# Attention edge stage: four-slot rotation, y0 products on ScalarE, a narrower first message

**Trace summary.** The page is one execution under the profiler, slowest core; times in us unless marked ns, Lnnn a source line. Parts: engine busy times, 40 slices in busy tenths (PEclk is TensorE's granted clock), DMA queues, the critical chain, the costliest instruction groups (busy, mean ns, idle before and its releaser), DMA issues. The chain is left out here.

```text
span 6683.7 us, 115797 instructions
## 1 busy us (share of the span) xinstructions
PE 5262.3 (79%) x27971; PEld 3981.1 (60%) x27971; DVE 5127.3 (77%) x16105; ACT 2438.6 (36%) x7499; POOL 3693.2 (55%) x3603
## 2 busy tenths in 40 slices
PE   2767676649999788886888888888888846688886
PEld 2544444435555655555788887888788845555555
DVE  5866666628888399985888888888888867679996
ACT  0111111128998433333333333333333322233332
POOL 0277777756776277771544444454454413257773
PEclk9999999999999799997888888888888866689998
DMA  4133333325556244452332333332232434434444
GB/s 190 45 98 92 92 96 89 97 71 130 132 132 128 67 111 112 111 105 75 83 78 76 76 78 79 75 78 77 78 79 75 69 85 118 108 89 112 113 112 82
DMA packets 542761, 633.98 MB, mean 95 GB/s; under 512 B 248790, under 2 KB 422646, under 8 KB 540390
## 3 DMA queue, kind: packets, MB, share of 16 engines
q0 software_dynamic: 160448, 283.14, 20.6%
q1 hardware_dynamic: 345382, 306.79, 15.4%
q10 hardware_dynamic: 36864, 43.27, 1.9%
HBM read 441.83 MB, written 199.61 MB: 96 GB/s over the span
## 5 line engine op out<-in xcount | busy, mean ns | idle before, releaser
L702 POOL DMA_INDIRECT l_nodes<-table,l_pay x1536 | 1523.0, 992 | 746.7 <-issue 405.0
L790 PE MATMUL pair<-l_msg,l_hot 128*128 128x384 f32 (+1 forms) x3072 | 1213.1, 540 | 180.4 <-DVE l_msg L860 154.2
L726 ACT ACTIVATE l_scaled<-l_nodes,l_pay 128x160 f32<-128x160 f32 x2560 | 858.1, 415 | 901.9 <-DMA l_nodes<-table,l_pay 680.8
L1392 POOL DMA_INDIRECT att_there<-table2s,att_pay x512 | 532.8, 1041 | 1034.4 <-DVE att_m L576 787.6
L790 PEld LDWEIGHTS pair<-l_msg,l_hot 128*128 128x128 f32 x3072 | 580.0, 199 | 615.1 <-issue 431.5
L443 PE MATMUL pair<-now,place_hot_t 26*128 26x128 f32 x1664 | 658.2, 497 | 0.0
L1410 ACT ACTIVATE att_m_t<-pair 96x128 f32<-96x128 f32 x1024 | 279.2, 273 | 954.1 <-PE pair L1486 954.1
L1392 POOL DMA_INDIRECT att_here<-table2d,att_pay x512 | 539.9, 1054 | 156.0 <-issue 156.0
L524 POOL DMA_INDIRECT sorted_s<-place_pay,sorted_row x416 | 413.6, 994 | 310.5 <-issue 310.5
L1486 PE MATMUL pair<-ident,att_m 128*128 128x128 f32 x3072 | 555.1, 298 | 0.0
L423 ACT ACTIVATE now<-pair 26x128 f32<-26x128 f32 x832 | 222.2, 267 | 889.9 <-PE pair L441 888.6
(11 more groups left out here) (340 smaller groups left out, 11454.3 us busy)
## 6 DMA issues: line engine op xcount, KB each, us to landing
krow<-keyrow SPq DMA_DIRECT2D x104, 512.0 KB, 5.3
agg<-l_acc SPq DMA_DIRECT2D x256, 192.0 KB
value<-att_value ACTq DMA_DIRECT2D x128, 320.0 KB
sum_value<-value SPq DMA_DIRECT2D x128, 320.0 KB
agg<-l_acc SPq DMA_DIRECT2D x128, 240.0 KB
l_nodes<-table,l_pay POOLq DMA_INDIRECT x1536
sorted_s<-fill SPq DMA_DIRECT2D x8, 2208.0 KB
l_pay<-sorted_s SPq DMA_DIRECT2D x128, 138.0 KB
```

What stands on the lines that cost most here:

```text
L702: pool.indirect_dma_start(out=nodes[b][:, g, :], out_offset=None, in_=table, in_offset=bass.IndirectOffsetOnAxis(ap=pay[b][:, g, 1:2].bitc ...
L726: act.activation(scaled[j.mod(2)][:, g, i, :], nodes[b][:, g, :], ACT.Copy, scale=y).then_inc(scaled_made, 1)
L790: mm = pe.matmul(sum_ps[j.mod(2)], hot[j.mod(2)][:, g, :], msg[j.mod(2)][:, g, :], start=(g == 0), stop=(g == G - 1))
L1392: pool.indirect_dma_start(out=rows[:, g, :], out_offset=None, in_=table, in_offset=bass.IndirectOffsetOnAxis(ap=pay[b][:, g, at:at + 1].bi ...
```

**Timings so far.**

| what | value |
|---|---|
| time, median of 3 runs | 6686.49 us |
| profiled execution, its own time | 6685.52 us |
| span of that execution in the trace | 6683.7 us |
| busy share of the span | PE 79%, PEld 60%, DVE 77%, ACT 36%, POOL 55% |
| first and last weight load of `att_m_t` | 3191.2 and 5352.8 us |
| busy in 4000 to 4500 us | PE 433.90, DVE 421.15, ACT 189.08, POOL 245.11 us |
| mean granted TensorE clock of 4000 to 4500 us | 0.88 |

**Computes.**

```python
def _cg_tp(s, v, y0, y1, w_ss, w_sv, w_vs, w_vv0, w_vv1):
    out_s = concatenate([w_ss * s * y0[:, None], w_vv0 * (einsum('eci,ei->ec', v, y1) / SQRT3)], axis=-1)
    out_v = concatenate([(w_sv * s)[:, :, None] * y1[:, None, :],
                         w_vs[..., None] * v * y0[:, None, None],
                         w_vv1[..., None] * (cross(v, y1[:, None, :]) / SQRT2)], axis=1)
    return (out_s, out_v)
```

**Patch.**

- The stage is written on `turns`: each engine runs `step(j)` slot by slot, with a loop body of four slots. Step j holds work of several slots: on TensorE the turn of the edge rows of slot j+2, the eight units of `m1` of slot j and `m2` of slot j-1 in one pipeline, and the radial matmuls of slot j+2 ahead of the last mix. Scratch is doubled and the edge rows are held four deep.
- `m1` has 352 columns for each edge and not 480: the `w1 * s` part is kept once (64 columns) and is multiplied by y1 after the mixing. A group of `m1` takes three transposes, and its mixing takes four matmuls with 96, 64, 64 and 128 rows.
- The products with y0 move from VectorE to ScalarE as copies with a scale for each partition, one to a group, placed between ScalarE's copies of the turned groups. The copy of `lin` moves to ScalarE too, with a new copy `vec_a`.
- The dot and cross products start from one outer product `pairs` of 3 by 96 for each edge; the wrapped components (`WRAP`, and the copies `y5`, `vv[3:5]`, and `wrap` in the node stage) go, so a table row is 160 floats and not 224.
- The stores of logits and values go to the SyncE queue.

The new code, cut:

```diff
-    tab_w = WRAP if layer == 1 else D
+    tab_w = D
...
-            def wrap(g):
-                tiles = slice(g * GT, (g + 1) * GT)
-                dve.wait_ge(table_out, 2 * GT * (g + 1))
-                for n in range(2):
-                    dve.tensor_copy(out[n][:, tiles, D:], out[n][:, tiles, CS:CS + 2 * CV]).then_inc(cells, 1)
...
+        pay = [sb(f"pay{b}", [P, G, WD]) for b in range(4)]
+        here, there, feat, scaled = (two(n, [P, G, D]) for n in ("here", "there", "feat", "scaled"))
+        m1, m2 = two("m1", [P, G, 352]), two("m2", [P, G, 480])
+        pairs1, pairs2 = two("pairs1", [P, G, 3, 96]), two("pairs2", [P, G, 3, 96])
...
+        PRODUCT, GATE, LOGIT, M2 = 11, 3, 4, 7
         w_ps = s.pair[0][:, :].rearrange("p (g c) -> p g c", g=G)
         m_ps = [s.bank[4], s.bank[5]]
         mix_ps = s.pair[3][:, :].rearrange("p (g c) -> p g c", g=G)
+        value_ps = [s.bank[2 + g // 2][:, D * (g % 2):D * (g % 2 + 1)] for g in range(G)]
+        turn_ps = s.bank[2][:, 320:448]
+        a_ps = s.bank[3][:, 320:448].rearrange("p (g c) -> p g c", g=G)
...
+        y_of = lambda j: pay[j.mod(4)][:, :, 3:6]
+        y0_of = lambda j, g: pay[j.mod(4)][:, g, 2:3]
...
+            def gather(j):
+                b = j.mod(2)
+                past(pool, feat_made, j - 2)
...
+            def copy_m(j, g):
+                past(act, m_turned, j - 1, G, g + 1)
+                act.activation(m_t[g % 2][0:96, 0:P], m_ps[g % 2][0:96, 0:P], ACT.Copy).then_inc(m_copied, 1)
+                act.activation(m_t[g % 2][:, P:3 * P], m_ps[g % 2][:, P:3 * P], ACT.Copy).then_inc(m_copied, 1)
+
+            def copy_m2(j, g):
+                past(act, m2_turned, j - 1, G, g + 1)
+                act.activation(m_t[g % 2][0:96, 0:P], m_ps[g % 2][0:96, 0:P], ACT.Copy).then_inc(m2_copied, 1)
+                act.activation(m_t[g % 2][:, P:], m_ps[g % 2][:, P:], ACT.Copy).then_inc(m2_copied, 1)
+
+            def take(j):
+                b = j.mod(2)
+                past(act, mixed, j)
+                act.activation(vec_a[b][:, :, :], a_ps, ACT.Copy).then_inc(taken, 1)
+                yield
+                act.activation(lin[b][:, :, :], mix_ps[:, :, 0:CS], ACT.Copy).then_inc(taken, 1)
+                yield
+                act.activation(sig[b][:, :, :], mix_ps[:, :, CS:CS + 96], ACT.Sigmoid).then_inc(taken, 1)
+                yield
+                past(act, m2_turned, j - 2, G)
+                past(act, taken, j, 3)
                 for g in range(G):
+                    act.activation(m2[b][:, g, 0:CS], sig[b][:, g, 0:CS], ACT.Copy, scale=y0_of(j, g)
+                                   ).then_inc(gate_scaled, 1)
+
+            def scale_vectors(j, chunks):
+                b = j.mod(2)
+                past(act, gate_steps, j, GATE)
+                for g in chunks:
+                    to = m2[b][:, g, 96:].rearrange("p (i c) -> p i c", i=3)[:, :, CS:CS + CV]
+                    act.activation(to, vv[b][:, g, :, :], ACT.Copy, scale=y0_of(j, g)).then_inc(vec_scaled, 1)
+
+            def copy_value(j):
+                b = j.mod(2)
+                past(act, mixed2, j)
+                if (j - 2).real():
+                    act.wait_ge(stored[b], Turn(j.n - b, j.r).times(16))
+                for h in range(2):
+                    act.activation(value[b][:, 2 * h:2 * h + 2, :],
+                                   s.bank[2 + h][:, 0:2 * D].rearrange("p (g c) -> p g c", g=2), ACT.Copy
+                                   ).then_inc(value_made, 1)
+
+            def scale_feat(j, chunks):
+                b = j.mod(2)
+                past(act, feat_made, j)
+                past(act, product_steps, j - 2, PRODUCT)
+                for g in chunks:
+                    act.activation(scaled[b][:, g, :], feat[b][:, g, :], ACT.Copy, scale=y0_of(j, g)
+                                   ).then_inc(scaled_made, 1)
+
+            def step(j):
+                if (j + 2).real():
+                    copy_attr(j + 2)
+                for g in range(G):
+                    if j.real():
+                        copy_m(j, g)
+                    if (j - 1).real() and g < 2:
+                        scale_vectors(j - 1, (2 * g, 2 * g + 1))
+                if (j + 2).real():
+                    scale_feat(j + 2, (0, 1))
+                parts = take(j) if j.real() else iter(())
+                for g in range(G):
+                    if (j - 1).real():
+                        copy_m2(j - 1, g)
+                    next(parts, None)
+                    if (j + 2).real() and g < 2:
+                        scale_feat(j + 2, (2 + g,))
+                if (j - 1).real():
+                    copy_value(j - 1)
+
+            turns(act, step, 2, 1)
...
+            def turn(j):
+                loaded(pe, j)
+                past(pe, w_made, j - 1)
+                past(pe, value_made, j - 4, 2)
                 settle(pe, passed)
+                pe.transpose(turn_ps, pay[j.mod(4)][:, :, :].rearrange("p g w -> p (g w)"), s.ident[:, :]
+                             ).then_inc(turned, 1)
+
+            def radial(j):
+                past(pe, at_copied, j)
+                past(pe, product_steps, j - 1, PRODUCT)
                 settle(pe, passed)
                 for g in range(G):
                     mm = pe.matmul(w_ps[:, g, 0:224], at_in[:, :], wt["rbf"][:, 224 * g:224 * (g + 1)], start=True,
                                    stop=True, skip_group_check=True)
+                mm.then_inc(w_made, 1)
+
+            def turn_first(j, g):
+                if g == 0:
+                    past(pe, product_steps, j, PRODUCT)
+                    settle(pe, passed)
+                pe.transpose(m_ps[g % 2][0:96, 0:P], m1[j.mod(2)][:, g, 0:96], s.ident[:, :])
+                for i in range(2):
+                    mm = pe.transpose(m_ps[g % 2][:, P * (i + 1):P * (i + 2)],
+                                      m1[j.mod(2)][:, g, 96 + P * i:96 + P * (i + 1)], s.ident[:, :])
+                mm.then_inc(m_turned, 1)
+
+            def mix_first(j, g):
+                mt = m_t[g % 2]
+                if g == 0:
+                    past(pe, gate_steps, j - 1, GATE)
+                    past(pe, value_made, j - 2, 2)
+                past(pe, m_copied, j - 1, 2 * G, 2 * g + 2)
+                settle(pe, passed)
+                pe.matmul(mix_ps[:, g, 0:D], mt[0:96, 0:P], wt["first_s"], start=True, stop=True, skip_group_check=True)
+                pe.matmul(a_ps[:, g, :], mt[0:64, P:2 * P], wt["first_v"][0:64, :], start=True, stop=True,
+                          skip_group_check=True)
+                pe.matmul(mix_ps[:, g, D:D + CV], mt[64:128, P:2 * P], wt["first_v"][64:128, :], start=True, stop=True,
+                          skip_group_check=True)
+                mm = pe.matmul(mix_ps[:, g, D + CV:D + 3 * CV], mt[:, 2 * P:3 * P], wt["first_bx"], start=True, stop=True,
+                               skip_group_check=True)
+                if g == G - 1:
+                    mm.then_inc(mixed, 1)
+
+            def turn_second(j, g):
+                if g == 0:
+                    past(pe, m2_steps, j, M2)
+                    past(pe, gate_scaled, j, G)
+                    past(pe, vec_scaled, j, G)
+                    settle(pe, passed)
+                pe.transpose(m_ps[g % 2][0:96, 0:P], m2[j.mod(2)][:, g, 0:96], s.ident[:, :])
                 for i in range(3):
+                    mm = pe.transpose(m_ps[g % 2][:, P * (i + 1):P * (i + 2)],
+                                      m2[j.mod(2)][:, g, 96 + P * i:96 + P * (i + 1)], s.ident[:, :])
+                mm.then_inc(m2_turned, 1)
+
+            def mix_second(j, g):
+                mt = m_t[g % 2]
+                if g == 0:
+                    past(pe, value_made, j - 1, 2)
+                if g == 2 and (j + 1).real():
+                    past(pe, taken, j, 3, 1)
+                past(pe, m2_copied, j - 1, 2 * G, 2 * g + 2)
+                settle(pe, passed)
...
+                if g == G - 1:
+                    mm.then_inc(mixed2, 1)
+
+            def step(j):
+                if (j + 2).real():
+                    turn(j + 2)
+                units = [(turn_first, mix_first, j, g) for g in range(G) if j.real()]
+                units += [(turn_second, mix_second, j - 1, g) for g in range(G) if (j - 1).real()]
+                for n, (turned_by, mixed_by, i, g) in enumerate(units):
+                    turned_by(i, g)
+                    if n > 0:
+                        before = units[n - 1]
+                        before[1](before[2], before[3])
+                if (j + 2).real():
+                    radial(j + 2)
+                if units:
+                    last = units[-1]
+                    last[1](last[2], last[3])
+
+            turns(pe, step, 2, 1)
...
+            def outer(st, pairs, v, j):
+
+                return st.did(dve.tensor_tensor(pairs, spread(v, 2, 3), spread(y_of(j), 3, 96), ALU.mult))
+
```

(182 more changed lines are left out.)

195 lines of the change are left out of this document (24 added, 171 removed).

**Forecast.** TensorE was taken to bind the attention stage; savings of 0.8, 1.5 and 0.5 us per slot, together 2.8 of 17.17, make 360 us over 128 slots. Forecast 6,330 us, 8 times in 10 between 6,190 and 6,520 us.

**Outcome.** New time over old: 1.1301, so slower.

The changed kernel takes 7560.58 us (median of 4 runs, 7543.82 to 7562.35), against 6686.57 us for the kernel before: a ratio of 1.1301, with a 95% interval of 1.1266 to 1.1336. It is slower by 874 us, and the time lies far above the forecast range of 6,190 to 6,520 us.

What follows compares the result with a forecast made beforehand.

Steps and rivals of the forecast that it cites:

- VectorE's wait for the gates: Attention stage before the change: VectorE waits 31.3 us in 400 for gates after the first mixing, read as TensorE binding.
- The wait for the turned edge rows: TensorE's stop for ScalarE's copy of the turned edge rows: gets a whole step of slack, saving 0.8 us per slot.
- The radial matmuls at full clock: Four radial matmuls per slot, 3.13 us at clock 0.53: no pause ahead any more, saving about 1.5 us per slot.
- The wait for the value copy that stays: TensorE's wait between the last mix and the next turn, 12.6 us in 400 before: claimed to stay.
- the way to no gain: ScalarE delays eight units by 0.4 us each, clock still falls in the remaining pause: 3.2 us return per slot, about 6,740 us.
- The four transposes: Four of a slot's 32 TensorE transposes, 0.12 us each, go away: saving 0.5 us per slot.
- ScalarE's copies: About 16 small scaled copies more per slot delay some transfers to TensorE: nothing in the sum, range widened upward.
- The sum: Attention stage: savings of 2.8 us from a slot of 17.17 us, 360 us over 128 slots.

**Why the prediction was wrong.**

**The main cause.** The change left TensorE at its lower clock for nearly the whole attention stage. Its granted clock from 4000 to 4500 us is 0.51, against 0.88 before, though it is busy for 95% of that time. A slot takes 23.91 us and not 17.03, and the stage is 862 us longer, which is the whole loss. The cause is the order of TensorE's work around the seam of two steps. There the radial group (the four radial matmuls of a slot) now comes ahead of the last mix, and a wait of about 1.0 us for the value copy follows right behind. With the radial group moved behind the last mix, two statements exchanged and no work added, the kernel took 6567.81 us at a clock of 0.88. With the order kept and six redundant transposes added in the wait at the start of each step, it took 6446.02 us at 0.96.

**What binds.** The prediction read TensorE as the binding engine, from what stopped it and from VectorE's wait for the gates. That was right, and more so after: VectorE fell from 84% to 45% busy and waits 13.3 us in a slot. Two counts were off without weight: VectorE went from 35 instructions a slot to 26, and not from 31, and ScalarE from 20 to 34, by 12 scaled copies and two others, where about 16 scaled copies were named.

**The wait for the turned edge rows, 0.8 us.** It is gone: in 400 us after the change no wait stands ahead of the radial matmuls.

**The radial matmuls at full clock, 1.5 us. This is the step that failed.** The prediction said they would run at full clock because no pause stands ahead of them. All 39 groups from 3600 to 4512 us take 3.33 us, half clock. The term was also too large, as it came from two groups of 3.19 and 3.13 us: of 53 groups of the kernel before, 8 took 1.75 us, 24 took 2.1 to 2.6 and 21 took 3.1 to 3.3, 2.62 in the mean, so that full clock could have won 0.9 us.

The prediction took the clock as something that TensorE has unless a pause takes it away. The trace of before already told more: from 3600 to 4200 us 30 of 35 groups ran with a low clock at least in part, and in all 30 the clock came up at the end of the group or within 3 us behind it. The units of the step came next and ran mostly at full clock. That the group brought the clock back is read from where the rises fall. In the changed kernel, too, no rise comes elsewhere: among the units TensorE is busy without a gap (18.00 of 18.00 us from 4278 to 4296 us) and the clock stays at 0.50.

The change moves the group from the beginning of a step to its end, with one mix between it and the wait for the value copy. So a rise, where there is one, is spent on a wait. A rise followed 7 of 38 radial groups, and all 7 were gone before the first units of the next step were through. With one more transpose in each unit of the first message the rises went to 28 of 38, each was lost in the same place, and the time was 7532.4 us: it is the loss at the seam that costs, not the want of rises.

**The wait for the value copy that stays.** The prediction kept it as a wait of its former length. That is right as a wait, 1.0 us in a step. What it set at nothing is the clock behind it: with the wait filled with transposes down to 0.35 us, the kernel was 1,115 us faster. The prediction did name a lost clock in the remaining pause, beside delays by ScalarE, as the way to no gain. But the 3.2 us in a slot that it gave the two are eight delays of 0.4 us by ScalarE, and the lost clock had no price. Without such delays the slot came out 9.5 us longer than forecast, 23.91 against 14.37 us (17.17 less 2.8).

**The four transposes, 0.5 us.** They went, and they matter little: put back, they left the clock at 0.55 and the slot at 23.88 us.

**ScalarE's copies.** They were the reason for the wide upper range, and they weren't the cause of the loss. TensorE waits 1.6 us in 400 for copies of turned groups, and the exchange of two TensorE statements won 993 us with ScalarE's order untouched. They do cost something once the clock is up. With the statements exchanged, the first mix of `m2` is held back up to 2.4 us in about every second slot, because ScalarE's scaled copies wait for late gathered rows, and each of the 18 falls of the clock from 3600 to 4500 us comes behind such a stop.

**The sum, where the clock is there.** With the pause filled, slots whose clock stays up take 14.3 us in the mean of 40, around the forecast 14.37. That agrees with the sum as a whole and not with its terms: these slots hold six more transposes and a shorter wait than was forecast, and the term for the radial matmuls was too large. The sum holds for a stage at 2.4 GHz, and the new order doesn't leave the stage there.

The Trainium skill, in "TensorE: Matmul & The Clock Gate", Part 1 (What's actually happening), says that the throttled clock is the default state and that activity releases it. The traces agree in part: before the change the clock came up behind 30 of 30 radial groups that met a low clock, but 18 us of work without a gap left it at 0.50 in the changed kernel. The same page, under "HAM oscillation — how this bites in real kernels", tells of a kernel whose waits of 3 to 5 us throw the clock back in each turn of a loop. Here the clock is thrown back in the same way, but shorter waits were enough: about 1.0 us for the value copy and then 0.40 us for the first copy of the next step, behind each of 7 rises.

**What stays open.** Why a rise follows one radial group and not the next isn't settled. In the changed kernel the 7 rises come 119.5 us apart, one in five slots, though each slot does the same work. Nor is it settled why some pauses leave the clock alone: with the same six transposes among the units and not in the pause, rises in the middle of a step held for 10 to 55 us, some across three pauses, and the kernel took 6908.19 us at a clock of 0.73. So added work won 652 us there too, and 462 us less than in the pause. Moving the turn of the edge rows two turns later mostly moved the pause (7301.6 us, clock 0.57), so a step without any pause wasn't tried. The runs with transposes added or put back and with the turn moved are single ones.

**What to carry to other kernels.**

Before moving a group of wide matmuls, look in the trace at what the granted clock does at its end. If it rises there, as here behind 30 groups of 30, the work behind the group may live on that rise, and a wait put between them can spend it. Read the granted clock by single windows through one turn of the loop, with the pauses beside it, and price a pause by the clock behind it, not by its length. If TensorE is busy 95% of the time and the time is worse than its work explains, look at the clock first; a cheap test is to put redundant work into the pause.

**What the runs showed of the hardware.**

- A stage in which TensorE was busy for 475.91 of 500 us stayed at a granted clock of 0.51, over some 3,000 us. From 4278 to 4296 us it had no gap at all (18.00 of 18.00 us), at 0.50: being busy wasn't enough to bring the clock up.
- Adding work made the kernel faster by 15% (7560.58 to 6446.02 us), as a wait of 1.02 us became one of 0.35 us.
- The same added transposes in another place gave 6908.19 us: where the work stands counted for the clock, and not only how much there is.
- Short waits went with the loss of the clock: 7 of 7 rises in the changed kernel, and 28 of 28 with the four transposes put back, were lost behind a wait of about 1.0 us and a second one of 0.3 to 0.4 us.
